# The last mixture-of-experts stage writes its result rows straight to their token's place, and reads them back with plain loads

## The edit

`stage7` now calls `sparse_moe` with `scatter=True`; `stage3` does not, and its instructions stay. In stage 7:

- `y_rows` has 2 x `T` rows more, a place for each token's first and second slot. For each slot the row number of this place is computed (`outid`): `tokr` is made so that TensorE's sum gives (23 + 8k + t) x 128 + p instead of t x 128 + p, with k the first or second slot, t the tile and p the row in it. Slots that are not used get a row of their own in the lower part of `y_rows` (`spare`). `rowid`, by which the block's rows are gathered, is cut out of the same number.
- After each block's copy POOL, and no longer SP, writes the buffer of `yo`, with an indexed transfer that puts each row in its place (a scatter). On POOL the scatter of block i - 6 stands behind the gather of block i (`LAG` = 6). `NG` and `NY` are 6 instead of 4.
- At the end SP waits for all scatters and issues 16 plain loads of 128 rows each into `yk`; POOL's 16 gathers are gone.

```
-            NG, NY = 4, 4
+            NG, NY = (6, 6) if scatter else (4, 4)
+            LAG = 6
...
+                    if scatter:
+                        for j in range(NY):
+                            sp.wait_ge(s_st[j], 16 * len(range(j, NB, NY)))
+                        for t in range(NT):
+                            for k in range(2):
+                                r = NB * P + k * T + t * P
+                                sp.dma_start(yk[:, k, t, :], y_rows[r:r + P, :]).then_inc(s_yk[t], 16)
...
+                    pool.wait_ge(s_rid, 2 if scatter else 1)
+                    for i in range(NB + (LAG if scatter else 0)):
+                        if i < NB:
+                            if i >= NG:
+                                pool.wait_ge(s_xTp, i - NG + 1)
+                            nc.gpsimd.indirect_dma_start(xg[:, i % NG, :], None, h_rows,
+                                                         bass.IndirectOffsetOnAxis(rowid[:, i:i + 1], 0)
+                                                         ).then_inc(s_got[i % NG], 16)
+                        if scatter and i >= LAG:
+                            b = i - LAG
+                            pool.wait_ge(s_yo, b + 1)
+                            nc.gpsimd.indirect_dma_start(y_rows, bass.IndirectOffsetOnAxis(outid[:, b:b + 1], 0),
+                                                         yo[:, b % NY, :], None).then_inc(s_st[b % NY], 16)
...
+                    if scatter:
+                        v.link(nc.vector.tensor_scalar(spare, iota[:, 0:32], float(P), pcol[:, 0:1], ALU.mult, ALU.add))
...
+                        at = NB + k * NT if scatter else 0
...
-                    v.link(nc.vector.tensor_copy(low_id, ps[:, 6, 0:32]))
-                    nc.vector.scalar_tensor_tensor(rowid, ps[:, 6, 32:64], float(P), low_id, ALU.mult, ALU.add).then_inc(s_rid, 1)
+                    if scatter:
+                        v.link(nc.vector.scalar_tensor_tensor(unused, ps[:, 6, 32:64], 0.0, spare, ALU.is_equal, ALU.mult))
+                        v.link(nc.vector.tensor_tensor(low_id, ps[:, 6, 0:32], unused, ALU.add))
+                        v.link(nc.vector.scalar_tensor_tensor(slot_f, ps[:, 6, 32:64], float(P), low_id, ALU.mult, ALU.add))
+                        v.link(nc.vector.tensor_scalar(slot_i, slot_f, float(-NB * P % T), None, ALU.add))
+                        v.mark(nc.vector.tensor_copy(outid, slot_f))
+                        nc.vector.tensor_scalar(rowid.bitcast(I32), slot_i, T - 1, None, ALU.bitwise_and).then_inc(s_rid, 1)
+                        v.settle()
+                        dve.sem_inc(s_rid, 1)
```

More of the change, by code:

```diff
@@ L1087, in sparse_moe @@
         def sparse_moe(tag, E, F, NB, W, WE, router, gate_col, s_weights, loads, ar, shared=False, bias=None,
-                       with_w5=False, store=False):
+                       with_w5=False, store=False, scatter=False):
             FT = -(-F // P)
@@ L1111, in sparse_moe @@
             low_id = ar.take([32])
-            rowid = ar.take([32], U32)
+            rowid, outid = ar.take([32], U32), ar.take([32], U32)
+            slot_f, slot_i, unused, spare = ar.take([32]), ar.take([32], I32), ar.take([32]), ar.take([32])
             le = ar.take([32, E])
@@ L1142, in _ @@
                                      h[:, i * NT // 2:(i + 1) * NT // 2, :]).then_inc(s_hrow, 16)
-                    for b in range(NB):
-                        sp.wait_ge(s_yo, b + 1)
-                        sp.dma_start(y_rows[b * P:(b + 1) * P, :], yo[:, b % NY, :]).then_inc(s_st[b % NY], 16)
+                    if scatter:
[5 more added lines that the diff above has]
+                                sp.dma_start(yk[:, k, t, :], y_rows[r:r + P, :]).then_inc(s_yk[t], 16)
+                    else:
+                        for b in range(NB):
+                            sp.wait_ge(s_yo, b + 1)
+                            sp.dma_start(y_rows[b * P:(b + 1) * P, :], yo[:, b % NY, :]).then_inc(s_st[b % NY], 16)
                     if store:
@@ new lines, in _ @@
+                    if not scatter:
+                        for j in range(NY):
+                            pool.wait_ge(s_st[j], 16 * len(range(j, NB, NY)))
+                        for t in range(NT):
+                            for k in range(2):
+                                nc.gpsimd.indirect_dma_start(yk[:, k, t, :], None, y_rows[0:NB * P, :],
+                                                             bass.IndirectOffsetOnAxis(sloti[:, k, t:t + 1].bitcast(U32), 0)
+                                                             ).then_inc(s_yk[t], 16)
@@ L1378, in _ @@
                     dve.wait_ge(s_inv, 1)
[L1379 to L1380 removed]
+                    if scatter:
[7 more added lines that the diff above has]
+                        dve.sem_inc(s_rid, 1)
+                    else:
+                        v.link(nc.vector.tensor_copy(low_id, ps[:, 6, 0:32]))
+                        nc.vector.scalar_tensor_tensor(rowid, ps[:, 6, 32:64], float(P), low_id, ALU.mult,
+                                                       ALU.add).then_inc(s_rid, 1)
                     def gated(u):
@@ L2105, in stage7 @@
         def stage7():
-            sparse_moe("stage7", NE7, F7, NB7, W7, UW7, rt7, 7, s_w7, LOADS7, Arena(regB, regC), store=True)
+            sparse_moe("stage7", NE7, F7, NB7, W7, UW7, rt7, 7, s_w7, LOADS7, Arena(regB, regC), store=True, scatter=True)
         stage0()
```

17 lines of the change are left out of this document (2 added, 15 removed).

## What the kernel has to compute

```
router_logits = x_flat @ gate_w.T
top_w, sel = jax.lax.top_k(router_logits, TOPK)          # TOPK = 2, E = 8
top_w = jax.nn.softmax(top_w, axis=-1)
tw = jnp.zeros((n, E), dtype=x.dtype).at[tok_ids, sel].add(top_w)
g = jnp.einsum('nd,efd->enf', x_flat, gate_proj)         # d = 256, f = 176
u = jnp.einsum('nd,efd->enf', x_flat, up_proj)
h = jax.nn.silu(g) * u
eo = jnp.einsum('enf,edf->end', h, down_proj)
out = jnp.einsum('end,ne->nd', eo, tw)
```

## The kernel as it stood

| | us |
|---|---|
| median of 3 runs | 976.05 (972.63 to 976.88) |
| the profiled execution | 975.31 |
| its span, first to last instruction | 973.5 |
| VectorE busy | 701.5 |
| TensorE matmuls busy | 638.0 |
| GpSimd busy | 188.4 |
| stage 7, from its first operation to the end | about 127 |
| of this after the last block's copy | 28.5 |

### Profiler output for the unedited kernel

How to read it: one execution, slowest core, us unless ns; L and a number is a source line. 1 busy time by engine, 2 the same in 40 slices (tenths; PEclk the granted TensorE clock), 3 DMA queues, 4 the chain that set the end, 5 groups by cost and what they waited for, 6 DMA issues and landing times. The chain is left out here.

```text
span 973.5 us, 9330 instructions
## 1 busy us (share of the span) xinstructions
PE 638.0 (66%) x2790; PEld 400.1 (41%) x2793; DVE 701.5 (72%) x1409; ACT 316.7 (33%) x535; POOL 188.4 (19%) x185
## 2 busy tenths in 40 slices
PE   4419999999954442999183378989880363339980
PEld 2304555555534332568052245555450132235540
DVE  6997698979967755975528849797859887853433
ACT  4004527545222321332223155446630232313210
POOL 0000001111100002442569000000013123004305
PEclk9758999999986665999686578889985576558995
DMA  9300003535566031344300031333445300013314
GB/s 241 91 12 0 6 0 61 91 65 87 87 171 170 0 130 33 109 120 100 112 30 0 0 87 44 87 72 89 110 77 139 78 1 0 0 49 92 93 59 129
DMA packets 57184, 71.17 MB, mean 73 GB/s; under 512 B 14152, under 2 KB 40656, under 8 KB 55984
## 3 DMA queue, kind: packets, MB, share of 16 engines
q1 hardware_dynamic: 44304, 42.52, 15.1%
q0 software_dynamic: 12832, 28.06, 14.6%
HBM read 43.43 MB, written 10.35 MB: 55 GB/s over the span
## 5 line engine op out<-in xcount | busy, mean ns | idle before, releaser
L519 PE MATMUL ps<-hT,regA 128*128 128x512 f32 x256 | 115.3, 593 | 1.0 <-ACT hT L435 1.0
L1762 PE MATMUL ps<-regD,regC 128*34 128x256 f32 x256 | 75.0, 420 | 22.9 <-ACT regD L1627 11.8
L690 POOL DMA_DIRECT2D yssm<-regB x19 | 22.9, 1205 | 245.9 <-DVE regB L642 245.9
L519 PEld LDWEIGHTS ps<-hT,regA 128*128 128x128 f32 x256 | 48.4, 190 | 51.9 <-issue 46.7
L530 PE MATMUL ps<-regA,regC 128*128 128x256 f32 x256 | 64.2, 396 | 6.9 <-DVE regC L649 5.4
L530 PEld LDWEIGHTS ps<-regA,regC 128*128 128x128 f32 x256 | 47.9, 194 | 31.9 <-DVE regC L649 20.7
L1160 POOL DMA_INDIRECT regA<-h_rows,regA x31 | 29.4, 947 | 141.9 <-DVE regA L1380 111.0
L445 ACT ACTIVATE regC<-ps 128x512 f32<-128x512 f32 x32 | 19.1, 597 | 92.8 <-PE ps L519 88.1
L1627 ACT ACTIVATE regD<-ps 128x512 f32<-128x512 f32 x64 | 38.1, 596 | 32.1 <-PE ps L1748 31.4
L634 DVE TENSOR_TENSOR_SCAN regB<-regB 128x512 f32<-128x512 f32 x38 | 44.5, 1212 | 2.8
L1762 PEld LDWEIGHTS ps<-regD,regC 128*34 128x34 f32 x256 | 25.1, 118 | 48.3 <-issue 19.1
(11 more groups left out here) (387 smaller groups left out, 1565.9 us busy)
## 6 DMA issues: line engine op xcount, KB each, us to landing
yssm<-regB POOLq DMA_DIRECT2D x19, 512.0 KB, 5.0
regC<-bc_rows SPq DMA_DIRECT2D x26, 256.0 KB, 3.9
yssm<-regC POOLq DMA_DIRECT2D x13, 512.0 KB, 6.9
regB<-in_L_w SPq DMA_DIRECT2D x4, 1088.0 KB, 11.7
y_rows<-regA SPq DMA_DIRECT2D x31, 128.0 KB, 2.5
y_rows<-regB SPq DMA_DIRECT2D x23, 128.0 KB, 1.7
regB<-in_L_w SPq DMA_DIRECT2D x1, 2176.0 KB, 12.9
regC<-in_L_W SPq DMA_DIRECT2D x2, 1024.0 KB, 5.8
```

The source lines that it names most:

```text
L519: m = nc.tensor.matmul(ps[:, 2 + 2 * (u % 2) + j, :], w[:, k * 2048 + c * P:k * 2048 + (c + 1) * P], hT[:, k, hf * HALF:(hf + 1) * HALF], ...
L690: nc.gpsimd.dma_start(y, hc[:, g % 2], accum_op=ALU.add).then_inc(s_y, 16)
L1762: m = nc.tensor.matmul(ps[0:VW, 6 + j % 2, (n % 2) * S:(n % 2 + 1) * S], vaug[:, 2 * b + kt, hd, :], prob[:, n % 4, kt * S:(kt + 1) * S], ...
```

## On the chip

Faster: a run takes 1.2% less time than it did.

| | before | after |
|---|---|---|
| median of 20 runs each, side by side, us | 977.12 | 967.59 |
| lowest to highest | 970.79 to 985.54 | 958.18 to 978.67 |
| span of the profiled execution | 973.5 | 966.2 |

The ratio of after to before is 0.9884, with a 95% interval from 0.9863 to 0.9906: 9 to 13 us faster. The chip has a second, slower state, and the ratio leaves out the executions counted to it, among them the four slowest of the changed kernel, while the two medians, over all 20 executions each, differ by 9.5 us, or 1.0%. The forecast was 965.3, with a range from 962.0 to 970.0.

What follows compares the result with a forecast made beforehand. It took GpSimd's pace of issuing gathers to bound the tail and TensorE the block loop. The tail gives 10.9 us, routing costs 0.9, scatters nothing: 10.0 less than 975.31, so 965.3 us, range 962.0 to 970.0.

Steps and rivals of the forecast that it cites:

- The end: From the last block's copy to the end of the span: 17.6 us in place of 28.5, a gain of 10.9.
- (a): Tail: GpSimd starts the last scatter 0.3 us after the last copy, the gap between two gathers.
- (b): Tail: the last scatter lands 2.7 us after its start, like a gather; bounds 2.1 and 5.2.
- (c): Tail: SP issues the plain loads; waits, one issue and the landing for the first tile take 2.9 us.
- (d): Tail: VectorE's adds set the pace, 1.04 us for each of 8 tiles, 8.3 us.
- (e): Tail: the last store of the output takes 3.4 us, as before.
- The routing: Path to the first gather: six VectorE operations instead of two, 0.9 us more, all on the path.
- The block loop: Scatters between gathers on GpSimd: a round of 2.5 us fits TensorE's 2.83, so they cost nothing.
- The slack: Block loop: block 7's gather lands at 890.15, TensorE turns it at 893.77, 3.6 us of slack.
- The long scatter: Rival, block loop: scatter issue outgrows its room, GpSimd becomes the bound; 975.5 at 1.9 us; chance 0.05 over 1.9, 0.07 for 1.28 to 1.9.
- The late landing: Rival, tail: last scatter lands in 5.2 us, costing 2.5, 967.8; chance 0.14 together with slower loads.
- Slow loads: Rival, tail: loads at 197 GB/s come slower than VectorE adds, 3.3 us more, 968.6; chance 0.14 together with slower landing.

Runs made afterwards that it cites:

- e7: Changed kernel with output stored in four pieces and second slots' loads issued by ACT; end 15.9 us, ratio to the kernel before 0.9842.
- e12: Changed kernel with output in four pieces and one 256 KB load a tile for both slots; end 15.8 us, ratio to the kernel before 0.9881.
- e3: Changed kernel with each block scattered twice, first to a tensor nobody reads; blocks 84.3 us, ratio to the kernel before 1.0132.
- e5: Changed kernel with the same scatter in stage 3 as well; stage 3 100.9 us against 98.2 before, ratio to the kernel before 0.9877.
- e2: Changed kernel with LAG = 5 instead of 6; blocks 74.4 us, ratio to the kernel before 0.9900.
- e4: Changed kernel with the 16 plain loads of the end issued by GpSimd instead of SP; end 20.1 us, ratio to the kernel before 0.9949.
- e1: Changed kernel with LAG = 4 instead of 6; blocks 102.7 us, ratio to the kernel before 1.0189.
- e8: Changed kernel, four output pieces, loads from SP and ACT, tiles 2 and 5 weighted by ACT and added by GpSimd; end 17.3 us, ratio to the kernel before 0.9837.

## Review

### Why the prediction was right

**What bounds the kernel** was read rightly: the end was the chain of indexed issues, and the block loop TensorE's.

**The end** was forecast at 17.6 us and took 17.6. By its terms: (a) the last scatter started 0.30 after the last copy (0.3); (b) it landed in 2.41 (2.7); (c) from there to the first add 2.98 (2.9, the waits included); (d) the adds 8.60 (8.3); (e) the last store 3.35 (3.4). That the sum comes out to the tenth is luck: (b) was 0.3 too long and (d) 0.3 too short.

On (b), a scatter landed sooner than a gather, 2.4 us against 2.7 to 2.8 in stage 7 of every profile that has both, as the plain transfers of the earlier trace rows hinted. The Trainium skill's remark in "DMA: Bandwidth & Descriptors", section "Anatomy of one DMA", on HBM as the slowest target would not have it so, and the 0.5 us that its formula would have added did not come. But the earlier trace rows has only the quieter of two groups: the 31 plain stores of 128 KB in stage 3 took 2.5 us from issue to landing in the same profile, no less than a load.

The reason given for (d) was partly wrong. VectorE needs 0.92 a tile where it runs through, not 1.04, and the loads come every 0.95: it stood idle before four of the tiles, 0.8 us in all without the wait for the first, where nearly none was forecast. So the adds alone do not set this pace. In e7 and e12 the adds took 8.1 us, half a microsecond less, because the transfers are not far behind.

**The routing** was put at 0.9 and cost 0.8.

**The block loop** was forecast to take the scatters for nothing, and the blocks took 71.4 us against 71.7. A scatter's issue took 0.97 to 1.01, and the gathers between them 0.97 instead of 0.94, which I had not foreseen; the room left was 0.3 us of 2.83. e3 gives the price beyond this room to within 0.2 us of the sum made by the prediction's own rule from these durations, and e5 shows the same rule in a loop that is too fast for it. The upper bound was read too low: the 1.2 us given as GpSimd's longest transfer instruction is the mean of the group in the earlier trace rows, whose longest took 1.46, above the limit of 1.28. e5's transfers of up to 1.44 show that an indexed one can come near that; in stage 7 of the changed kernel none took over 1.09.

**The slack** of 3.6 us by which a gather leads was counted with a landing of 2.8. e2 shows a landing of 4.6 that a slack of 0.6 does not cover, and the changed kernel itself had one of 4.2; that the slack of distance 6 is larger than the median landing asks for is what it is good for.

**The sum** was 10.0 us less, and stage 7 became 10.4 shorter. The median of 967.59 lies in the range. Against the median of the 20 runs of before it is 9.5 less. It is 2.3 above the forecast: 1.8 because the kernel before ran at a median of 977.12 and not at the 975.31 that I counted from, and 0.5 because the gain was smaller. The profiled execution alone would have shown 7.3, and misled by the 3.1 us of the stages ahead.

**The rivals** did not come. The long scatter loses as computed when it is made real (e3); its 997 at three gathers' length was added up wrongly, 965.3 and 31 are 996.3. The late landing did not occur: the last scatter, which is on the chain, landed in 2.40 to 2.42 us in every profile that has one. Slow loads (197 GB/s) did not occur either, the engines moved 257 to 279 GB/s from 954 to 962:

```profile
954.00:958.00 4.00, 0.00 (x0) 0.00 (x0) 3.13 (x7) 0.00 (x0) 0.00 (x0) 0.50 0.83 257
958.00:962.00 4.00, 0.00 (x0) 0.00 (x0) 3.55 (x9) 0.00 (x0) 0.00 (x0) 0.50 0.84 279
```

### What to carry to other kernels

An indexed transfer that stands at the end of a chain can be turned round: write each row to its place while another engine sets the pace, and read it back plainly. Before doing so, add up the round of the engine that issues both, gaps included and with room for some longer transfers, and compare it with the round of the engine that sets the pace; the same edit gained 10 us in a loop of 2.83 us and nothing in one of 2.14. And put the new waiting instruction far enough behind the gathers that are queued after it, with room for late landings and not only for the median.

### What the runs showed of the hardware that I had not expected

- On GpSimd an indexed transfer of 128 rows occupied 0.94 to 1.01 us in stage 7 (the first gather of the stage 1.08) and left a gap of 0.30; a plain load of as many rows took 0.54 from one to the next (e4). In stage 3 of e5 single indexed ones took up to 1.44; why is not settled.
- A scatter of 128 rows of 1 KB landed 2.4 us after its start, a gather of as many rows in 2.7 (transfers of the changed kernel).
- Gathers and scatters in turn took 0.97 to 1.01 us each in the changed kernel's blocks, where gathers alone took 0.94.
- Single gathers took up to 4.6 us to land where the median is 2.8 (e2). What delays them is not settled; nothing was tried for it.
- In e1 TensorE waited 1.6 to 2.1 us for rows at eight turns (0.25 at a ninth), and nine whole blocks ran at a granted clock of 0.58 to 0.67 instead of 1.00; in e3 it waited 0.7 to 1.2 us at each of the last 13 turns and kept 1.00.
- VectorE's add with both inputs in SBUF took 0.83 to 0.95 us instead of 0.48 beside an add on GpSimd (e8).
